# A feed-forward tail on one core: the first quantisation scale moved ahead of a barrier, the second step on x and part of the second pass moved to GpSimd

## The chip, the core and the metric

The kernel runs on one core of a Trainium2 chip. Its time is the device time of one execution in microseconds (us); several executions are made and the median is taken. A profile of one further execution gives the times of single instructions.

TensorE multiplies matrices into PSUM. VectorE (DVE), ScalarE (ACT) and GpSimd (POOL) work element by element on SBUF, VectorE and ScalarE also on PSUM. SyncE (SP) issues DMAs. Each engine works through its own queue in order and waits only on semaphores.

## The reference, cut to what matters

A token mixer and a differential attention give h, of 16 x 256 rows and 256 columns. The last part is a quantised gated feed-forward on the normalised h:

```python
def _act_fake_quant(x, clip_factor):
    scale = sigmoid(clip_factor) * max(abs(x)) / 127
    return clip(round(x / scale), -128, 127) * scale

xq = _act_fake_quant(x, clip_x[0])                    # x: 4096 rows, 256 columns
gate = xq @ weight_fake_quant(w_gate).T               # 704 hidden columns
up = xq @ weight_fake_quant(w_up).T
h2 = _act_fake_quant(silu(gate) * up, clip_down[0])   # one scale over all of it
out = h + h2 @ weight_fake_quant(w_down).T
```

Both scales are a maximum over the whole tensor. So the first pass (gate, up, product) can't begin before all of x is known, and the second (down) not before the whole first pass is over.

## The kernel before

Two blocks of instructions stand one after the other, with a barrier of all engines between them. The first holds the mixer and the attention of all 16 batches; x lies at its end turned in `x2t` (128 partitions, 2 x 4096), and VectorE has put each batch's largest absolute value into `amx` (L1625). The last batch's transposes and ScalarE's copy of them (L1177) are the last work of that block.

The second block is the feed-forward. Its 4096 rows are cut into 8 chunks (`NC`) of 512 (`CH`), its 704 hidden columns into 6 tiles (`NI`), the last of 64 rows.

First the scale: VectorE reduces `amx` to one value for each partition (`top`, L2251), TensorE turns it (`spread_top`, L2330), VectorE takes the largest (`lead`, L2245), TensorE spreads it to all partitions by a product with ones (L2332), VectorE makes the scale `scl` (L2247), its inverse `inv` (L2249) and the combined scales `sga` (L2253). Meanwhile GpSimd writes the constants and zeroes the unused half of the last hidden tile over all chunks (L2169), and ScalarE loads its Silu table.

Rounding is done in three steps: multiply by the inverse and add a large constant (`MAGIC`), which rounds; clamp from below while the constant is taken off again; clamp from above. For x, ScalarE does the first step for chunks 0 and 1 (L2193), GpSimd for chunks 2 to 7 (`magic_of`, L2173), one each chunk, ahead of that chunk's products. VectorE does the other two (`quantise`, L2257 and L2260), for chunk c + 1 just behind the first product of chunk c.

First pass, for each tile: TensorE makes gate and up into a ring of three pairs of PSUM banks (L2350); ScalarE takes Silu of gate into a ring of three buffers `sil` (L2202); for even tiles VectorE multiplies (L2279), for odd ones ScalarE copies up out (L2208) and GpSimd multiplies (L2183). A Silu waits until the product of three tiles before has read its buffer (`made`). VectorE takes the largest absolute value of half a chunk at a time (`largest`, L2270). So GpSimd's queue for a chunk is: rounding of x for the next chunk, products 1, 3 and 5.

Then the second scale is found in the same way. Second pass: ScalarE rounds `hid` (`hid_magic`, L2212), chunk 0 in two halves, the others whole, and scales down's output (`scale_down`, L2219). VectorE clamps twice (`hid_quantise`, L2304 and L2308) and adds h (`finish`, L2315). TensorE makes down (L2362, `down`) and turns it back (L2372, `turn_down`). Its order is down(0), down(1), turn(0), down(2), turn(1), and so on; VectorE's is quantise 0, 1, 2, finish 0, quantise 3, finish 1, and so on; ScalarE's is round c + 2, scale c. GpSimd is idle.

Of the kernel before, what the change touches and what calls it, by code (L numbers as in the profile page):

```python
# [204 lines left out]
def build(nc, xt, xn, wa, ba, ob, wbt, maskt, outw, lng, lnb, wq, wk, wv, wo, nw, bo, dwt,  # L205
# [3 lines left out]
    with ExitStack() as keep:  # L209
# [17 lines left out]
        sig = kept("sig", [P, 2])  # L227
        W = {n: sem(n + "_weights_loaded") for n in "mixer bias out_b out_w norm wo qkv clip".split()}
# [12 lines left out]
        s_passed = sem("passed")  # L241

# [9 lines left out]
        with ExitStack() as work:  # L252
# [107 lines left out]
            with nc.Block() as block:  # L360
# [762 lines left out]

                @block.scalar
                def _(act):
# [314 lines left out]
                    schedule(act, head, tick, tail)  # L1440

# [437 lines left out]

                @block.gpsimd  # L1880
                def _(pool):
# [11 lines left out]
                    nc.gpsimd.memset(magicp, MAGIC).then_inc(s_id, 1)  # L1893

# [217 lines left out]
        with ExitStack() as ffn:  # L2112
            def sb(name, shape, dt=F32):
# [7 lines left out]
            top = sb("top", [P, 2])  # L2121
            lead = sb("lead", [1, 2])
            row = sb("row", [1, P])
            scl = sb("scl", [P, 2])
            inv = sb("inv", [P, 2])
            magic = sb("magic", [P, 1])
            sga = sb("sga", [P, 2, NI])
# [14 lines left out]
            F = {n: sem("ffn_" + n) for n in """constants inverse_ready top_ready top_turned top_found top_spread scale_ready  # L2142
                x_magic x_floor xq_ready gate_done up_done silu_done ups_ready even_ready odd_ready hid_max chain
                hid_halved hid_magic first_clamp hq_ready down_done scaled down_turned out_ready""".split()}
# [18 lines left out]
            with nc.Block() as block:  # L2163
                @block.gpsimd
                def _(pool):
                    nc.gpsimd.memset(magic[:], MAGIC).then_inc(F["constants"], 1)
                    nc.gpsimd.memset(row[:], 1.0).then_inc(F["constants"], 1)
                    pool.wait_ge(F["constants"], 2)
                    nc.gpsimd.memset(hid[ROWS[-1]:P, NI - 1, :], 0.0).then_inc(F["constants"], 1)  # L2169

                    def magic_of(c):
                        v = x2t[:, :, cols(c)]
                        nc.gpsimd.tensor_scalar(v, v, inv[:, 0:1], MAGIC, ALU.mult, ALU.add).then_inc(F["x_magic"], 1)  # L2173

                    pool.wait_ge(F["constants"], 3)
                    pool.wait_ge(F["inverse_ready"], 1)
                    for c in range(NC):
                        if 0 < c < NC - 1:
                            magic_of(c + 1)
                        for t in range(1, NI, 2):  # L2180
# [3 lines left out]
                                                    sil[0:r, t % 3, :], ALU.mult).then_inc(F["odd_ready"], 1)  # L2184

                @block.scalar
                def _(act):
                    act.wait_ge(F["constants"], 2)
                    nc.scalar.activation(ups[:, 0, 0:1], magic[:], ACT.Silu)
                    act.wait_ge(F["inverse_ready"], 1)  # L2190
                    for c in range(2):
                        v = x2t[:, :, cols(c)]
                        nc.scalar.activation(v, v, ACT.Identity, bias=magic[:], scale=inv[:, 0:1]  # L2193
                                             ).then_inc(F["x_magic"], 1)
# [29 lines left out]
                    hid_magic(hid[:, 0:NI // 2, cols(0)], F["hid_halved"])  # L2224
                    hid_magic(hid[:, NI // 2:NI, cols(0)], F["hid_magic"])
                    hid_magic(hid[:, :, cols(1)], F["hid_magic"])
                    act.wait_ge(F["scale_ready"], 2)
                    for c in range(NC):
                        if c + 2 < NC:
                            hid_magic(hid[:, :, cols(c + 2)], F["hid_magic"])  # L2230
                        scale_down(c)

                @block.vector
                def _(ve):
                    done = [0]
# [6 lines left out]
                    def scale_of(j):  # L2242

                        ve.wait_ge(F["top_turned"], j + 1)
                        nc.vector.tensor_reduce(lead[:, j:j + 1], turned, AX.X, ALU.max).then_inc(F["top_found"], 1)  # L2245
                        ve.wait_ge(F["top_spread"], j + 1)
                        link(nc.vector.tensor_scalar(scl[:, j:j + 1], spread, sig[:, j:j + 1],  # L2247
                                                     1.0 / QMAX, ALU.mult, ALU.mult))
                        nc.vector.reciprocal(inv[:, j:j + 1], scl[:, j:j + 1]).then_inc(F["inverse_ready"], 1)  # L2249

                    nc.vector.tensor_reduce(top[:, 0:1], amx[:], AX.X, ALU.max).then_inc(F["top_ready"], 1)  # L2251
                    scale_of(0)
                    nc.vector.tensor_scalar(sga[:], sgu[:], scl[:, 0:1], None, ALU.mult).then_inc(F["scale_ready"], 1)  # L2253

                    def quantise(c):
                        ve.wait_ge(F["x_magic"], c + 1)
# [6 lines left out]
                    def largest(c, half):  # L2263

                        t = half * NI // 2
                        if c == 0:
                            ve.wait_ge(F["constants"], 3)
# [23 lines left out]
                    scale_of(1)  # L2291
                    nc.vector.tensor_scalar(sda[:], swd[:], scl[:, 1:2], None, ALU.mult).then_inc(F["scale_ready"], 1)

                    def hid_quantise(c):

                        if c >= 2:
                            ve.wait_ge(F["down_done"], c - 1)
                        n = NI // 2
                        for a, b in ((0, n), (n, NI)) if c == 0 else ((0, NI),):
                            if b < NI:  # L2300
                                ve.wait_ge(F["hid_halved"], 1)
                            else:
                                ve.wait_ge(F["hid_magic"], c + 1)
# [124 lines left out]
```

## Time and profile before

| | us |
|---|---|
| median of 3 runs (lowest, highest) | 724.21 (718.51, 724.63) |
| the profiled execution | 723.84 |
| its span | 722.1 |
| busy in the span: TensorE, VectorE, ScalarE, GpSimd | 608.0, 577.1, 382.9, 434.6 |
| block 1 ends, first matmul of the first pass, ScalarE's rounding of hid starts | 608.07, 613.20, 676.08 |
| GpSimd idle before its first product in block 1 (starts at 10.01) | 0.99 |

The span runs from the first to the last instruction; the execution's own time is 1.7 us more. In a timeline a row is: start, length, engine, line of the kernel, operation, what it writes and reads, its shape; in brackets the idle time of the engine just before and what ended it. PEld is TensorE's weight load. Where several alike follow each other (x2, x12) the length is that of the group. Starts of neighbouring VectorE rows lie a little closer than their lengths, since an instruction starts while the one before drains.

### The profile page before, as it was taken

How to read it: one execution, taken by the hardware profiler on the slowest of the kernel's cores; microseconds unless marked ns; L12 is line 12 of the kernel's file. 1: busy time of each engine (PE TensorE's matmuls, PEld its weight loads, DVE VectorE, ACT ScalarE, POOL GpSimd, SP SyncE). 2: the span in 40 equal slices, each digit the busy share in tenths (PEclk: the TensorE clock that was granted, in tenths of full speed). 3: DMA queues.
4: the chain of work that ended last, by engine and by line, in shares of the span. 5: the costliest groups of instructions: out<-in, count | busy, mean ns of one | idle time of the engine just before them, and what ended most of it. 6: DMA issues, size and time to landing. Idle time of an engine off the chain costs nothing. (4 is left out here: it accounts for less than half of the span.)

```text
span 722.1 us, 14135 instructions
## 1 busy us (share of the span) xinstructions
PE 608.0 (84%) x4483; PEld 377.7 (52%) x4490; DVE 577.1 (80%) x1051; ACT 382.9 (53%) x729; POOL 434.6 (60%) x475
## 2 busy tenths in 40 slices
PE   4366889898989999998989899998967983898397
PEld 3244646565757566665757566665644442332143
DVE  3576587898888898989898998989849665699786
ACT  1351445454555556464555556464525445688694
POOL 5222566776677768786877868786637564576100
PEclk9666899999999999999999999999989897799699
DMA  8318255252617071635437071634254200000024
GB/s 217 94 38 196 89 118 143 34 164 44 170 37 192 15 203 47 157 112 92 150 55 190 20 198 52 152 117 88 90 86 135 43 2 0 0 1 0 1 88 146
DMA packets 95461, 68.22 MB, mean 94 GB/s; under 512 B 5056, under 2 KB 95168, under 8 KB 95424
## 3 DMA queue, kind: packets, MB, share of 16 engines
q1 hardware_dynamic: 95424, 67.75, 36.8%
q8 instruction: 20, 0.33, 0.2%
q14 instruction: 17, 0.14, 0.1%
HBM read 38.11 MB, written 29.36 MB: 93 GB/s over the span
## 5 line engine op out<-in xcount | busy, mean ns | idle before, releaser
L1527 DVE TENSOR_REDUCE nm<-rg 128x2 f32<-128x512 f32 x256 | 165.9, 684 | 36.6 <-PE rg L490 34.1
L1159 ACT ACTIVATE pr<-ex 128x512 f32<-128x512 f32 x256 | 138.3, 593 | 66.2 <-PE ex L490 65.0
L1938 POOL TENSOR_TENSOR pair<-pr 128x1024 f32<-128x1024 f32 x64 | 150.4, 2357 | 21.0 <-ACT pr L1159 20.9
L490 PE MATMUL rg<-kst,qst 96*128 96x256 bf16 x512 | 94.6, 282 | 9.3 <-DVE nm L1527 4.8
L490 PE MATMUL ex<-qst,kst 98*128 98x256 bf16 x512 | 80.1, 278 | 6.2 <-DMA qst<-mrow 5.8
L490 PE MATMUL osum<-pr,vs 128*32 128x256 f32 x1024 | 76.2, 391 | 1.2 <-DVE tt L1555 1.1
L490 PEld LDWEIGHTS rg<-kst,qst 96*128 96x128 bf16 x512 | 39.2, 99 | 60.6 <-DVE nm L1527 40.0
L490 PE MATMUL gen<-ewt,ekv 128*128 128x256 f32 x256 | 64.8, 400 | 1.6 <-POOL ekv L1930 1.2
L490 PEld LDWEIGHTS ex<-qst,kst 98*128 98x128 bf16 x512 | 46.4, 98 | 29.5 <-ACT pr L1159 10.2
L1567 DVE RECIPROCAL yw<-yw 128x256 f32<-128x256 f32 x32 | 56.1, 1753 | 1.1
L490 PEld LDWEIGHTS gen<-ewt,ekv 128*128 128x128 f32 x256 | 48.6, 199 | 11.1 <-DVE rest L1578 1.5
L1952 POOL TENSOR_TENSOR spl<-rest,spl 128x512 bf16<-128x512 f32 x32 | 37.0, 1160 | 27.4 <-ACT spl L1222 27.1
L1908 POOL TENSOR_SCALAR var<-mv 128x2 f32<-128x2 f32 x48 | 9.2, 192 | 67.2 <-DVE mv L1510 66.2
L1946 POOL TENSOR_TENSOR ot<-tt 128x256 f32<-128x256 f32 x32 | 23.3, 729 | 36.7 <-DVE tt L1555 36.6
L2183 POOL TENSOR_TENSOR hid<-ups,sil 128x512 f32<-128x512 f32 (+1 forms) x24 | 30.9, 1290 | 22.6 <-ACT ups L2208 22.6
L490 PE MATMUL osum<-pair,ones 128*32 128x256 f32 x512 | 41.4, 397 | 0.3 <-DVE tt L1555 0.3
L490 PEld LDWEIGHTS osum<-pr,vs 128*32 128x32 f32 x1024 | 26.4, 110 | 28.4 <-issue 16.9
L2202 ACT ACTIVATE sil<-banks,sga 128x512 f32<-128x512 f32 (+1 forms) x48 | 32.7, 683 | 12.4 <-DVE hid L2279 7.3
L490 PE MATMUL gen<-ows,yt 128*128 128x256 f32 x128 | 33.6, 408 | 4.7 <-DVE yt L1570 4.7
L1259 ACT ACTIVATE junk<-gen 128x256 f32<-128x256 f32 x32 | 11.9, 378 | 47.1 <-PE gen L493 47.1
L1146 ACT ACTIVATE hw<-hw,shift,rst 128x256 f32<-128x256 f32 x32 | 17.5, 593 | 36.4 <-POOL shift L1915 36.4
L1897 POOL TENSOR_TENSOR rst<-var,expo 128x2 f32<-128x2 f32 x48 | 34.3, 714 | 4.0
(144 smaller groups left out, 1269.1 us busy)
## 6 DMA issues: line engine op xcount, KB each, us to landing
split_scratch<-spl SPq DMA_DIRECT2D x32, 384.0 KB, 2.9
qst<-split_scratch SPq DMA_DIRECT2D x32, 384.0 KB, 5.9
kst<-split_scratch SPq DMA_DIRECT2D x32, 384.0 KB, 7.6
split_scratch<-spl SPq DMA_DIRECT2D x32, 256.0 KB, 3.0
xts<-in_xt SPq DMA_DIRECT2D x16, 256.0 KB, 2.9
xns<-in_xn SPq DMA_DIRECT2D x16, 256.0 KB, 3.1
split_scratch<-spl SPq DMA_DIRECT2D x32, 128.0 KB, 2.0
out_h<-x2t SPq DMA_DIRECT2D x8, 512.0 KB, 2.9
```

What stands on the lines that cost most here:

```text
L490: return nc.tensor.matmul(o, a, b, start=start, stop=stop)
L1146: last = nc.scalar.activation(dst[:, i, :], src[i], ACT.Identity, bias=shift[:, which, i:i + 1], scale=rst[:, which, i:i + 1])
L1159: nc.scalar.activation(pr[:, u % 4, 2 * half:2 * half + 2, :], ex[:, half, :], ACT.Exp, scale=float(FH) ** -0.5).then_inc(S["exp_done"], 1)
L1259: nc.scalar.activation(junk[:, i, :], gen[:, bank, i * E:(i + 1) * E], ACT.Square, scale=float(E) ** -0.5, accum_out=sq[:, i:i + 1]).then_ ...
L1527: nc.vector.tensor_reduce(nm[:, b[1] % 2, j // 4 % 2, c:c + 2], rg[:, n % 2, :].rearrange("p (s k) -> p s k", s=2), AX.X, ALU.max, negate= ...
L1567: link(nc.vector.reciprocal(yw[:, c, :], yw[:, c, :]))
L1897: nc.gpsimd.tensor_tensor(dst, src, expo[:], ALU.pow).then_inc(s, 1)
L1938: nc.gpsimd.tensor_tensor(ps2[:, m % 2], pr[:, 2 * m % 4], pr[:, 2 * m % 4 + 1], ALU.add).then_inc(S["pair_ready"], 1)
L1946: nc.gpsimd.tensor_tensor(ot[:, b[1] % 2, g, :], tt[:, 0:L], tt[:, L:2 * L], ALU.add).then_inc(S["combined"], 1)
L1952: nc.gpsimd.tensor_tensor(spl[:, side, 2, :], rest[:, side, :], spl[:, side, 1, :], ALU.subtract).then_inc(S["qk_split"], 1)
L2183: nc.gpsimd.tensor_tensor(hid[0:r, t, cols(c)], ups[0:r, t // 2, :], sil[0:r, t % 3, :], ALU.mult).then_inc(F["odd_ready"], 1)
L2202: nc.scalar.activation(sil[0:r, t % 3, :], gup[0:r, t % 3, 0, :], ACT.Silu, scale=sga[0:r, 0, t:t + 1]).then_inc(F["silu_done"], 1)
```

## The change

The constants, the scales and the semaphores of the feed-forward live through both blocks. In the first block, behind everything else in each engine's queue, stand now the chain to the first scale, the rounding of x for chunk 0 (on VectorE), `sga` and a first Silu. For chunk 1 ScalarE rounds x; for chunks 2 to 7 GpSimd rounds (`round_x`) and then takes the constant off (`whole_x`), so that VectorE has one clamp of both bounds. GpSimd's queue for a chunk c is now: product 1, rounding of x for chunk c + 2, product 3, second step for c + 2, product 5. The zeroing is split: chunk 0 at the block's start, the rest behind product 1 of chunk 0.

In the second pass chunks 0 and 1 go tile by tile: VectorE rounds the first tile of chunk 0 and the first two of chunk 1, ScalarE the others, VectorE clamps each tile twice, and TensorE runs both output halves of a tile as soon as it is there. Of chunks 3 to 7 GpSimd rounds tiles 4 and 5, all five in a row once the twelve tiles are ready; ScalarE rounds the other four tiles, and does so behind `scale_down` instead of ahead of it.

```diff
+        first = kept("first_silu", [P, 1])
+        unit = kept("unit", [P, 1])
...
+                    pe.wait_ge(F["constants"], 2)
+                    pe.wait_ge(S["osum_read"], 2 * NB)
+                    pe.wait_ge(F["top_ready"], 1)
+                    nc.tensor.transpose(osum[0:1, 0, 0:P], top[:, 0:1], ident[:]).then_inc(F["top_turned"], 1)
+                    pe.wait_ge(F["top_found"], 1)
+                    mm(osum[:, 1, 0:1], row[:], lead[:, 0:1]).then_inc(F["top_spread"], 1)
...
+                    act.wait_ge(F["constants"], 2)
+                    nc.scalar.activation(first[:], magic[:], ACT.Silu)
...
+                    nc.vector.tensor_reduce(top[:, 0:1], amx[:], AX.X, ALU.max).then_inc(F["top_ready"], 1)
...
+                    nc.vector.reciprocal(inv[:, 0:1], scl[:, 0:1]).then_inc(F["inverse_ready"], 1)
+                    ve.wait_ge(F["inverse_ready"], 1)
+                    ve.wait_ge(S["x2T_copied"], CH // L)
+                    nc.vector.tensor_scalar(x2t[:, :, 0:CH], x2t[:, :, 0:CH], inv[:, 0:1], MAGIC, ALU.mult, ALU.add
+                                            ).then_inc(F["x_magic"], 1)
+                    nc.vector.tensor_scalar(sga[:], sgu[:], scl[:, 0:1], None, ALU.mult).then_inc(F["scale_ready"], 1)
...
+                    nc.gpsimd.memset(magic[:], MAGIC).then_inc(F["constants"], 1)
+                    nc.gpsimd.memset(row[:], 1.0).then_inc(F["constants"], 1)
+                    nc.gpsimd.memset(unit[:], 1.0)
...
-                    nc.gpsimd.memset(hid[ROWS[-1]:P, NI - 1, :], 0.0).then_inc(F["constants"], 1)
+                    nc.gpsimd.memset(hid[ROWS[-1]:P, NI - 1, cols(0)], 0.0).then_inc(F["constants"], 1)
...
+                    def whole_x(c):
+                        v = x2t[:, :, cols(c)]
+                        pool.wait_ge(F["x_magic"], c + 1)
+                        nc.gpsimd.tensor_scalar(v, v, unit[:], -MAGIC, ALU.mult, ALU.add).then_inc(F["x_whole"], 1)
...
                     for c in range(NC):
-                        if 0 < c < NC - 1:
-                            magic_of(c + 1)
                         for t in range(1, NI, 2):
...
+                            if c == 0 and t == 1:
+                                pool.wait_ge(F["odd_ready"], 1)
+                                nc.gpsimd.memset(hid[ROWS[-1]:P, NI - 1, CH:], 0.0).then_inc(F["constants"], 1)
+                                pool.wait_ge(F["constants"], 4)
+                            if c < NC - 2 and t < NI - 1:
+                                (round_x if t == 1 else whole_x)(c + 2)
+
+                    pool.wait_ge(F["inverse_ready"], 2)
+                    pool.wait_ge(F["tile_ready"], 2 * NI)
+                    stand(pool)
+                    for c in range(3, NC):
+                        v = hid[:, NI - 2:NI, cols(c)]
+                        nc.gpsimd.tensor_scalar(v, v, inv[:, 1:2], MAGIC, ALU.mult, ALU.add).then_inc(F["hid_magic"], 1)
...
-                    hid_magic(hid[:, 0:NI // 2, cols(0)], F["hid_halved"])
-                    hid_magic(hid[:, NI // 2:NI, cols(0)], F["hid_magic"])
-                    hid_magic(hid[:, :, cols(1)], F["hid_magic"])
+                    for t in range(1, NI):
+                        hid_magic(hid[:, t, cols(0)], F["tile_magic"])
+                    for t in range(2, NI):
+                        hid_magic(hid[:, t, cols(1)], F["tile_magic"])
+                    hid_magic(hid[:, :, cols(2)], F["rest_magic"])
                     act.wait_ge(F["scale_ready"], 2)
                     for c in range(NC):
-                        if c + 2 < NC:
-                            hid_magic(hid[:, :, cols(c + 2)], F["hid_magic"])
                         scale_down(c)
+                        if c + 3 < NC:
+                            hid_magic(hid[:, 0:NI - 2, cols(c + 3)], F["rest_magic"])
...
                     def quantise(c):
+                        if c >= 2:
+                            ve.wait_ge(F["x_whole"], c - 1)
+                            nc.vector.tensor_scalar(xq[:, :, cols(c)], x2t[:, :, cols(c)], -QMAX - 1.0, QMAX,
+                                                    ALU.max, ALU.min).then_inc(F["xq_ready"], 1)
+                            return
...
+                    def hid_tile(c, t):
+
+                        n = c * NI + t + 1
+                        v = hid[:, t, cols(c)]
+                        if t <= c:
+                            ve.wait_ge(F["inverse_ready"], 2)
+                            link(nc.vector.tensor_scalar(v, v, inv[:, 1:2], MAGIC, ALU.mult, ALU.add))
+                        else:
+                            ve.wait_ge(F["tile_magic"], c * (NI - 1) + t - c)
+                        nc.vector.tensor_scalar(hq[:, c, t], v, MAGIC - QMAX - 1.0, MAGIC, ALU.max, ALU.subtract
+                                                ).then_inc(F["tile_floor"], 1)
+                        ve.wait_ge(F["tile_floor"], n)
+                        nc.vector.tensor_scalar(hq[:, c, t], hq[:, c, t], QMAX, None, ALU.min).then_inc(F["tile_ready"], 1)
...
+                    def down_tiles(c):
+                        for t in range(NI):
+                            r = ROWS[t]
+                            pe.wait_ge(F["tile_ready"], c * NI + t + 1)
+                            for k in range(NK):
+                                last = nc.tensor.matmul(dnt[c][:, k, :], wdt[0:r, t, k * P:(k + 1) * P],
+                                                        hq[0:r, c, t, :], start=t == 0, stop=t == NI - 1)
+                        last.then_inc(F["down_done"], 1)
...
-                    down(0)
-                    for c in range(1, NC):
+                    down_tiles(0)
+                    down_tiles(1)
+                    turn_down(0)
+                    for c in range(2, NC):
                         down(c)
                         turn_down(c - 1)
```

## Rows read from the trace of the kernel before

**Rows 1.** Stretches: length, busy us of PE, PEld, DVE, ACT, POOL; clock, DMA share, GB/s.
```profile
613.00:616.00 3.00, 2.39 (x6) 1.04 (x8) 1.01 (x3) 0.70 (x2) 0.00 (x0) 0.50 0.00 0
...
629.00:632.00 3.00, 2.78 (x8) 1.04 (x8) 3.00 (x3) 1.70 (x3) 1.87 (x2) 0.50 0.03 8
...
650.00:670.00 20.00, 17.42 (x72) 5.98 (x72) 19.93 (x21) 16.72 (x28) 13.34 (x11) 1.00 0.00 1
```

**Rows 2.** Timeline around the barrier, all engines.
```profile
606.34 1.09 PE L493 MATMUL gen<-ident,x 128*128 128x128 f32 x4 [3.95 <-ACT x L1146]
...
608.33 1.28 ACT L2189 ACT_TABLE_LOAD   x1 [0.26 <-PEq L360]
...
608.61 3.51 POOL L2169 MEMSET hid<- 64x4096 f32 x1
...
608.69 0.37 PE L2330 MATMUL banks<-ident,top 128*1 128x128 f32 x1 [1.26 <-POOL row L2167]
...
610.31 0.16 DVE L2249 RECIPROCAL inv<-scl 128x1 f32<-128x1 f32 x1
610.39 1.77 DVE L2253 TENSOR_SCALAR sga<-sgu,scl 128x12 f32<-128x12 f32 x1
...
613.20 0.13 PEld L2350 LDWEIGHTS banks<-xq,wgt 128*128 128x128 bf16 x2 [3.27 <-DVE xq L2260]
```

**Rows 3.** Timeline of VectorE in one chunk of the first pass.
```profile
651.58 1.75 DVE L2270 TENSOR_REDUCE hmx<-hid 128x1 f32<-128x1536 f32 x1
...
653.89 1.06 DVE L2257 TENSOR_SCALAR xq<-x2t 128x1024 bf16<-128x1024 f32 x1
...
654.99 0.43 DVE L2260 TENSOR_SCALAR xq<-xq 128x1024 bf16<-128x1024 bf16 x1
...
655.33 0.74 DVE L2279 SCALAR_TENSOR_TENSOR hid<-banks,sga,sil 128x512 f32<-128x512 f32 x1
...
658.31 1.74 DVE L2270 TENSOR_REDUCE hmx<-hid 128x1 f32<-128x1536 f32 x1
```

**Rows 4.** Timeline of chunks 0 and 1, then GpSimd in the chunk of rows 3.
```profile
617.70 1.27 POOL L2183 TENSOR_TENSOR hid<-ups,sil 128x512 f32<-128x512 f32 x1 [5.58 <-ACT ups L2208]
...
620.51 1.27 POOL L2183 TENSOR_TENSOR hid<-ups,sil 128x512 f32<-128x512 f32 x1 [1.54 <-ACT ups L2208]
...
623.44 0.74 DVE L2279 SCALAR_TENSOR_TENSOR hid<-banks,sga,sil 128x512 f32<-128x512 f32 x1
...
624.68 2.93 POOL L2183 TENSOR_TENSOR hid<-ups,sil 128x512 f32<-128x512 f32 x2
624.74 1.75 DVE L2257 TENSOR_SCALAR xq<-x2t 128x1024 bf16<-128x1024 f32 x1 [0.56 <-POOL x2t L2173]
...
626.53 1.37 DVE L2260 TENSOR_SCALAR xq<-xq 128x1024 bf16<-128x1024 bf16 x1
...
628.61 0.72 PE L2350 MATMUL banks<-xq,wut 128*64 128x512 bf16 x2 [2.23 <-DVE hid L2279]
...
652.06 1.11 POOL L2173 TENSOR_SCALAR x2t<-x2t,inv 128x1024 f32<-128x1024 f32 x1
...
653.14 1.26 POOL L2183 TENSOR_TENSOR hid<-ups,sil 128x512 f32<-128x512 f32 x1
```

**Rows 5.** Timeline of the second pass, all engines.
```profile
676.08 8.90 ACT L2212 ACTIVATE hid<-hid,magic,inv 128x1536 f32<-128x1536 f32 x4 [5.26 <-DVE inv L2249]
...
691.43 3.07 PE L2362 MATMUL banks<-x2t,wdt 128*128 128x512 bf16 x12
...
692.78 1.75 DVE L2304 TENSOR_SCALAR x2t<-hid 128x3072 bf16<-128x3072 f32 x1
...
694.56 0.96 DVE L2308 TENSOR_SCALAR x2t<-x2t 128x3072 bf16<-128x3072 bf16 x1
695.56 1.22 DVE L2315 TENSOR_TENSOR x2t<-banks,hall 128x1024 f32<-128x1024 f32 x1
...
699.52 3.07 PE L2362 MATMUL banks<-x2t,wdt 128*128 128x512 bf16 x12
```

More of the change, by code:

```diff
@@ L2292, in _ @@
+                    for t in range(NI):
+                        hid_tile(0, t)
                     nc.vector.tensor_scalar(sda[:], swd[:], scl[:, 1:2], None, ALU.mult).then_inc(F["scale_ready"], 1)
                     def hid_quantise(c):
[L2296 to L2303, printed above, removed]
-                            last = nc.vector.tensor_scalar(hq[:, c % 2, a:b], hid[:, a:b, cols(c)],
-                                                           MAGIC - QMAX - 1.0, MAGIC, ALU.max, ALU.subtract)
@@ L2316, in finish @@
                                                 hrows[:, c * TT:(c + 1) * TT, :], ALU.add).then_inc(F["out_ready"], 1)
-                    hid_quantise(0)
-                    hid_quantise(1)
+                    for t in range(NI):
+                        hid_tile(1, t)
                     for c in range(NC):
@@ L2326, in _ @@
                 def _(pe):
-                    def spread_top(j):
-                        pe.wait_ge(F["top_ready"], j + 1)
-                        nc.tensor.transpose(turned, top[:, j:j + 1], ident[:]).then_inc(F["top_turned"], 1)
-                        pe.wait_ge(F["top_found"], j + 1)
-                        nc.tensor.matmul(spread, row[:], lead[:, j:j + 1], start=True, stop=True
-                                         ).then_inc(F["top_spread"], 1)
-                    pe.wait_ge(F["constants"], 2)
-                    spread_top(0)
                     for c in range(NC):
@@ L2352, in _ @@
                                 last_mm.then_inc(F[s], 1)
-                    spread_top(1)
+                    pe.wait_ge(F["top_ready"], 2)
+                    nc.tensor.transpose(turned, top[:, 1:2], ident[:]).then_inc(F["top_turned"], 1)
+                    pe.wait_ge(F["top_found"], 2)
+                    nc.tensor.matmul(spread, row[:], lead[:, 1:2], start=True, stop=True).then_inc(F["top_spread"], 1)
+                    def down_tiles(c):
+                        for t in range(NI):
+                            r = ROWS[t]
[4 more added lines that the diff above has]
+                        last.then_inc(F["down_done"], 1)
                     def down(c):
-                        pe.wait_ge(F["hq_ready"], c + 1)
-                        if c >= 2:
-                            pe.wait_ge(F["scaled"], c - 1)
+                        pe.wait_ge(F["hq_ready"], c - 1)
+                        pe.wait_ge(F["scaled"], c - 1)
                         for k in range(NK):
```

74 lines of the change are left out of this document (37 added, 37 removed).

## The prediction, made before the result was known

> **What bounds the kernel now.** I read the busy time of stretches first [rows 1], then the timeline around the barrier [rows 2], then VectorE and GpSimd inside one chunk of the first pass [rows 3, 4], then the second pass [rows 5]. The attention part, 608 of the 722 us, is touched only by three small memsets, so it is priced with the barrier. In the first pass VectorE is full: 19.93 of 20.00 us [rows 1]. From one largest-value reduction to the same one a chunk later is 658.31 - 651.58 = 6.73 us [rows 3], made of three products, two reductions, and quantising x: a first clamp of 1.06 (1.10 to the next start) and a second of 0.34 from start to start, 654.99 to 655.33 [rows 3]. GpSimd has three products of 1.26 and one rounding step of 1.11, 4.9 of 6.73 us [rows 4]. Between the barrier and the first matmul, 608.33 to 613.20, nothing useful runs but a serial chain [rows 2]. In the second pass all of TensorE, VectorE and ScalarE are near full: down(2) starts at 691.43, down(4) at 699.52, a pitch of 4.05 [rows 5].
>
> One thing decides this case. **VectorE and GpSimd block each other.** The first clamp starts at 653.89 while GpSimd's product runs from 653.14 to 654.40, and ends 0.55 after it [rows 3, 4]. In chunk 1 it takes 1.75 and the second clamp 1.37 beside two queued products [rows 4]. The 12-column scale at 610.39 takes 1.77, to 612.16, behind a memset that ends at 612.12 [rows 2]. So each of these VectorE instructions waits out the GpSimd instruction that runs, and GpSimd then waits for it; two products take 2.93 instead of 2.53 [rows 4]. The products and reductions of VectorE (0.74, 1.74) are not stretched.
>
> **The barrier.** Now: transposes of the last x2 end at 607.43, barrier 0.26, then from the transpose of the maxima at 608.69 to the inverse at 610.31 + 0.16 takes 1.78 [rows 2]; after it come the ScalarE rounding and two clamps, to 613.20. After: the same 1.78 chain can begin at 607.43, behind the x2 transposes on TensorE's queue, so the inverse is there at 609.2; the x rounding on VectorE costs about 0.7 (a 1024-column f32 pass, bounded by 0.55 alone and 1.06 contended), the scale 0.2 now that no memset runs; barrier 0.26, so the block starts at 610.4; clamps 0.6 and 0.45, plus up to 0.4 for the shortened memset (3.51 x 512/4096 = 0.44). The first matmul comes at 611.7: 1.5 earlier. ScalarE's 1.28 Silu table load, now in the first block, ends at 609.6, under that chain. The three extra memsets at the head of GpSimd's queue (0.1 to 0.2 each) lie in the 0.99 us that it idles before its first product there, by the table; without that cover they cost 0.4.
>
> **Chunk 0 gives it back.** The rest of the zeroing, 3.51 x 7/8 = 3.07, is now on GpSimd between its first product and everything else; the first product ended at 617.70 + 1.27 [rows 4], and ends 1.5 earlier, at 617.5. Then memset to 620.6, rounding of chunk 2 to 621.8, second product to 623.05, second step to 624.15, third product to 625.4. The second product ended at 621.78 before [rows 4]. Silu of (chunk 1, tile 0) needs its buffer, so it starts at 623.1, and the product (1,0) on VectorE at 623.85, against 623.44 before [rows 4]. The 1.5 is gone by there, and TensorE stands 2.3 idle.
>
> **Chunks 1 to 5.** Now the clamp at 624.74 waited for rounding of x and then for products, and the second clamp too, 626.53 + 1.37 [rows 4]. After, x is whole at 624.15, the only clamp waits for the third product and ends at 626.0, against 627.90: 1.9 regained. From there GpSimd is the bound: 3 x 1.26 + 2 x 1.11 + 0.55 blocked by the clamp = 6.55, say 6.6 with handovers, against 6.73; VectorE alone would need 6.73 - 0.34 = 6.39. Walked through, the product of (3,0) falls at 637.35; before it was at 639.8, two pitches ahead of the product that ends where the clamp at 653.89 starts (653.2). That is 2.4. Three chunks at 6.6 and one at 6.39 to 6.6 add 0.13 each and 0.1 to 0.3: **3.0 by the end of the first pass**. Bounds: if handovers cost 0.1 at each of five steps the pitch is 7.0 and all is lost, 0; if VectorE sets the pitch, 0.2 x 5 more, 4.0.
>
> **Second pass.** I count from T, the start of ScalarE's rounding (676.08 now). A VectorE pass of 3072 columns takes 1.75 from f32 and 0.96 in bf16, of 1024 columns 0.6 and 0.43 [rows 3, 5]; by these 512 columns take 0.43 and 0.30, and a tile 0.67, with the rounding on VectorE 1.1. ScalarE rounds 9216 columns in 8.90 [rows 5], about 0.5 to 0.7 a tile, and stays ahead. Chunk 0: 1.1 + 5 x 0.67 = 4.5; the scale 0.2; chunk 1: 2 x 1.1 + 4 x 0.67 = 4.9; so the twelfth tile is ready at T + 9.6. TensorE follows it to T + 10.1 and turns chunk 0 by T + 11.1. ScalarE's rounding of chunk 2 ends at about T + 8.7. VectorE then needs 1.7 + 0.95 for chunk 2, T + 12.3, where now down(2) starts at T + 15.35: 3.1 ahead. But this is where GpSimd lets go its five roundings of 1.11, back to back. Each goes in ahead of a clamp or under the final add (1.22, not blocked): one delays the second clamp of chunk 2 (down(2) at T + 13.3), two run under the add, the second reaching 1.05 into the first clamp of chunk 3, the fourth delays its second clamp by 1.1 (down(3) at T + 19.2), the last runs under the next add. Sum 3.2 lost of 3.4. down(4) starts at T + 23.2 against T + 23.44. **Gain 0.25**, and the pitch stays 4.05, since TensorE and VectorE hold it; taking a third of the rounding from ScalarE buys nothing. Bounds: without the blocking, 3.5; if GpSimd gets in once more, a loss of 0.9.
>
> The order at T + 9.6 is a tie. The Trainium skill (SBUF — State Buffer, "Who interferes with whom") says issue order decides: the first holds the shared port pair for its whole instruction and the second fully blocks, while a VectorE instruction with one SBUF input outside the two-port modes does not contend. By that rule the add never waits, which no row here shows beside GpSimd; and if GpSimd issues first at T + 9.6, one more 1.11 is lost and the sum is 2.2 instead of 3.3.
>
> **Sum:** 3.0 + 0.25 = 3.3 off the profiled execution (span 722.1, itself 723.84), 720.5; off the median 724.21, 720.9. I say 720.6.
>
> **Rivals.** (a) GpSimd's five roundings fall clear of the clamps, and VectorE sets the first pass: 3.3 + 3.2 = 6.5, up to 4.0 + 3.5 = 7.5 off: 716.7 to 717.7. Against: the stretched clamps [rows 4]. Chance 0.27, of it 0.18 below 717. (b) The change does not speed the first pass at all: handovers make the GpSimd pitch 6.7 or more, the zeroing costs its 1.5, and the second pass gives 0 to -0.9: 723.5 to 725. For it: GpSimd's 6.55 leaves only 0.18 to the old pitch. Chance 0.17. (c) Slower: **the clock after the 2.3 us gap of TensorE in chunk 1**. Now a gap of 2.23 at 626.4 is followed by a granted clock of 0.50, that is 1.2 GHz, from 629 to 632 [rows 1, 4]; at that level 6 matmuls took 2.39, 0.40 each [rows 1], so the 24 of a chunk need 9.6, against 6.6. My walk has some 3.4 us of it, hidden. Each further whole chunk at that level costs 3.0: one cancels the gain, two give 720.6 + 6 = 726.6, three 729.6. Against: the rows show it lifted after 3 us in the same place. Chance 0.06.
>
> A fourth, inside the range: the Trainium skill (TensorE: Matmul & The Clock Gate, "PE-mode transpose") says full rate doesn't engage for transposes. Only transposes fill T + 10.1 to T + 13.3. The rows put the idle-then-slow case at 2.23 us idle, here 3.2 with transposes in it, so down(2) would run at 1.2 GHz, 1.9 longer; VectorE's own delay to T + 19.2 covers it in my forecast, but not in (a), where it would take 1.5.
>
> The forecast itself has 0.50, with 718.5 to 722.8 as its own range. The range, 715.3 to 724.6, takes in most of (a) and (b). A measurement here tells 1% (7.2 us) from no change. Faster by over that: all that lies below 717, 0.18, and 0.02 of unknown gains. Slower: 0.03 from the far part of (c). Within: 0.77.
>
> **What would show it.** First matmul 1.5 after the change of block start (about 611.7); zeroing of 3.07 on GpSimd in chunk 0 with a Silu waiting for it; one clamp per chunk from chunk 2, stretched to about 1.1; chunk pitch 6.55 to 6.65 with GpSimd over 95% busy, against 6.39; TensorE clock 0.50 for some 3 us in chunk 1; first 12 tiles ready at T + 9.6; clamps of chunks 2 and 3 taking 1.0 to 1.1 longer than 1.75 or 0.96, each beside a GpSimd rounding; down(4) 23.2 after T; later pitch 4.05. Wrong it would be most easily in the GpSimd pitch, and in who comes first at T + 9.6.

## The result and the profile after

The changed kernel is slower: median 730.25 us of 20 executions (720.44 to 740.49) against 721.44 of 20 before (718.51 to 732.60), ratio 1.0075, 95% interval 1.0043 to 1.0106. This ratio leaves out the executions over 1.5% above the fastest of their kernel (8 of 20 after, 3 of 20 before), so the medians of all executions lie further apart, at 1.012. Forecast was 720.6, with a range of 715.3 to 724.6. The profiled execution took 724.73 (span 723.0), the third shortest of the 20. Its trace shows the cause once; that longer executions have it more often is read from one more trace of this kernel and one of its first half, below.

The attention part is the same in every kernel here but for small additions at its ends, and it ends anywhere from 601.7 to 611.5 us after the start. So I compare two stretches of each trace: from the start of VectorE's last reduction of x (L1625 before, L1647 after) to the reduction that opens the second scale ("first part"), and from there to the span's end ("second part").

| kernel | first part | second part | clamps of x over 2 us |
|---|---|---|---|
| before | 67.81 | 48.06 | none |
| changed | 69.27 | 47.31 | 5.98 |
| changed, again | 73.74 | 47.32 | 5.96, 5.47 |
| first_alone | 77.36 | 48.41 | 5.98, 5.23, 5.47 |
| second_alone | 67.81 | 47.25 | none |
| yield_clamp | 65.77 | 47.30 | 2.55 |
| self_wait | 63.88 | 47.27 | none |
| rows128 | 63.98 | 47.35 | none |
| round_last | 69.48 | 47.01 | 2.49, 4.68, 2.15 |
| zero_early | 64.98 | 47.27 | 5.54 |
| two_clamps | 69.39 | 47.29 | none |
| barrier_alone | 66.28 | 48.03 | none |
| best3 | 60.68 | 47.31 | none |
| best2 | 60.67 | 44.95 | none |

The timeline at the barrier (compare [rows 2]), with the zeroing and the Silu behind it:

```profile
606.42 0.69 DVE L1647 TENSOR_REDUCE amx<-x 128x1 f32<-128x512 f32 x1 [2.47 <-ACT x L1165]
...
609.28 0.75 DVE L1913 TENSOR_SCALAR x2t<-x2t,inv 128x1024 f32<-128x1024 f32 x1
...
610.50 1.03 DVE L2291 TENSOR_SCALAR xq<-x2t 128x1024 bf16<-128x1024 f32 x1 [0.33 <-PEq L372]
...
612.04 0.13 PEld L2390 LDWEIGHTS banks<-xq,wgt 128*128 128x128 bf16 x2 [3.34 <-DVE xq L2294]
...
617.87 3.08 POOL L2217 MEMSET hid<- 64x3584 f32 x1
...
623.49 1.27 ACT L2242 ACTIVATE sil<-banks,sga 128x512 f32<-128x512 f32 x2 [2.95 <-POOL hid L2213]
```

The first weights come 5.62 us after the start of the last reduction; before it was 613.20 - 606.23 = 6.97. So 1.35 are gained, and given back behind the zeroing: ScalarE waits 2.95 for product 3. That was forecast. What follows was not. The rows are VectorE, GpSimd, ScalarE's copy of up for product 1 and the first matmul that waits for VectorE, in chunk 1 (compare [rows 4]); "product 5" is GpSimd's product for tile 5, and so on:

```profile
624.28 0.75 DVE L2313 SCALAR_TENSOR_TENSOR hid<-banks,sga,sil 128x512 f32<-128x512 f32 x1 [2.49 <-ACT sil L2242]
624.47 2.49 POOL L2213 TENSOR_TENSOR hid<-ups,sil 64x512 f32<-64x512 f32 x2
624.65 0.69 ACT L2248 ACTIVATE ups<-banks,sga 128x512 f32<-128x512 f32 x1
624.95 5.98 DVE L2287 TENSOR_SCALAR xq<-x2t 128x1024 bf16<-128x1024 f32 x1
626.93 1.12 POOL L2200 TENSOR_SCALAR x2t<-x2t,inv 128x1024 f32<-128x1024 f32 x1
628.02 1.26 POOL L2213 TENSOR_TENSOR hid<-ups,sil 128x512 f32<-128x512 f32 x1
629.26 1.12 POOL L2205 TENSOR_SCALAR x2t<-x2t,unit 128x1024 f32<-128x1024 f32 x1
...
631.64 1.06 PE L2390 MATMUL banks<-xq,wut 128*64 128x512 bf16 x2 [4.46 <-DVE hid L2313]
...
633.50 1.26 POOL L2213 TENSOR_TENSOR hid<-ups,sil 64x512 f32<-64x512 f32 x1 [3.12 <-ACT ups L2248]
```

The clamp comes up at 624.95, inside product 5 of chunk 0 (the 64-row one). It does not get its turn when that ends (625.7), nor behind product 1, the rounding or product 3. It ends at 630.93, 0.55 after the last GpSimd instruction, at 630.38, when GpSimd has nothing ready. VectorE loses four turns running and waits out five GpSimd instructions. I call this shut out. TensorE stands 4.46 idle by it.

In chunk 4 of the same trace it is as forecast (compare [rows 3]):

```profile
648.10 2.49 POOL L2213 TENSOR_TENSOR hid<-ups,sil 64x512 f32<-64x512 f32 x2
648.49 0.69 ACT L2248 ACTIVATE ups<-banks,sga 128x512 f32<-128x512 f32 x1
649.37 0.74 DVE L2313 SCALAR_TENSOR_TENSOR hid<-banks,sga,sil 128x512 f32<-128x512 f32 x1
650.02 1.12 DVE L2287 TENSOR_SCALAR xq<-x2t 128x1024 bf16<-128x1024 f32 x1
650.58 1.55 POOL L2200 TENSOR_SCALAR x2t<-x2t,inv 128x1024 f32<-128x1024 f32 x1
...
655.70 0.74 DVE L2313 SCALAR_TENSOR_TENSOR hid<-banks,sga,sil 128x512 f32<-128x512 f32 x1
```

The clamp waits for product 1 and goes next, and the rounding takes 1.55 because it waits. The pitch is 655.70 - 649.37 = 6.33.

The second pass (compare [rows 5]):

```profile
677.73 9.29 ACT L2252 ACTIVATE hid<-hid,magic,inv 128x512 f32<-128x512 f32 x10 [5.27 <-DVE inv L2329]
...
687.40 1.75 DVE L2355 TENSOR_SCALAR x2t<-hid 128x3072 bf16<-128x3072 f32 x1
687.67 9.75 POOL L2227 TENSOR_SCALAR hid<-hid,inv 128x1024 f32<-128x1024 f32 x5 [13.87 <-DVE x2t L2343]
689.18 1.76 DVE L2358 TENSOR_SCALAR x2t<-x2t 128x3072 bf16<-128x3072 bf16 x1
691.00 3.08 PE L2413 MATMUL banks<-x2t,wdt 128*128 128x512 bf16 x12 [1.69 <-DVE x2t L2358]
...
692.00 2.65 DVE L2355 TENSOR_SCALAR x2t<-hid 128x3072 bf16<-128x3072 f32 x1
694.67 1.75 DVE L2358 TENSOR_SCALAR x2t<-x2t 128x3072 bf16<-128x3072 bf16 x1
...
700.42 3.07 PE L2413 MATMUL banks<-x2t,wdt 128*128 128x512 bf16 x12
```

VectorE comes first at T + 9.67, and three clamps are longer by 0.80, 0.90 and 0.79 than the 0.96 and 1.75 of [rows 5], each beside a GpSimd rounding. down(2) starts at T + 13.3, down(4) at T + 22.7 (T = 677.73). VectorE's final add beside a GpSimd rounding, at 690.87, took 1.21, and 1.22 where GpSimd idles.

### The profile page after: what moved, and what is told of

It is laid out like the page before. It is cut to its first block and busy times, and to the rows that moved or that the text cites. A ratio compares the mean times of both kernels' runs of the same rounds, so it can differ in the third digit from the quotient of the medians.

```text
span 723.0 us, 14180 instructions
## 1 busy us (share of the span) xinstructions
PE 610.5 (84%) x4490; PEld 379.2 (52%) x4490; DVE 583.4 (81%) x1068; ACT 378.5 (52%) x734; POOL 451.3 (62%) x488
## 5 line engine op out<-in xcount | busy, mean ns | idle before, releaser
L1978 POOL TENSOR_TENSOR pair<-pr 128x1024 f32<-128x1024 f32 x64 | 150.4, 2357 | 20.7 <-ACT pr L1178 20.6
L2213 POOL TENSOR_TENSOR hid<-ups,sil 128x512 f32<-128x512 f32 (+1 forms) x24 | 30.2, 1266 | 15.2 <-ACT ups L2248 15.2
L2390 PE MATMUL banks<-xq,wut 128*128 128x512 bf16 (+1 forms) x96 | 31.1, 408 | 7.3 <-DVE hid L2313 7.2
```

Of the source, the lines that this page charges most:

```text
L1978: nc.gpsimd.tensor_tensor(ps2[:, m % 2], pr[:, 2 * m % 4], pr[:, 2 * m % 4 + 1], ALU.add).then_inc(S["pair_ready"], 1)
L2213: nc.gpsimd.tensor_tensor(hid[0:r, t, cols(c)], ups[0:r, t // 2, :], sil[0:r, t % 3, :], ALU.mult).then_inc(F["odd_ready"], 1)
L2390: last_mm = nc.tensor.matmul(gup[0:r, t % 3, n, :], w[:, k, t * P:t * P + r], xq[:, k, cols(c)], start=k == 0, stop=k == NK - 1)
```

## The experiments

Ratios are to the kernel before, run on the same chip.

**again** runs the changed kernel unaltered.

> The changed kernel once more, unaltered, for a second profile and more runs. Theory A (starvation): VectorE's single clamp of x in chunk 1 took 5.98 us beside five GpSimd instructions that followed each other without a wait, so VectorE does not get its turn between two GpSimd instructions as the prediction had it, at least not always; how often this happens is chance. Expect again a spread of 15 us or more between executions, a ratio of 1.004 to 1.012 to the kernel before, and in the profile at least one clamp of x over 3 us. Rival B (clock): the loss is slow TensorE clock after the gap that the zeroing makes in chunk 1; expect every execution alike within a few us and clamps of 1.0 to 1.8 us, the loss standing in stretches at a granted clock of 0.50. Rival C: it is in the second pass, where GpSimd rounds five chunks in a row; expect clamps of the second pass over 4 us.

729.30 (721.18 to 734.26), ratio 1.0038 (0.9988 to 1.0088). Two clamps are shut out, in chunks 1 and 5. In chunk 5:

```profile
646.83 2.49 POOL L2213 TENSOR_TENSOR hid<-ups,sil 64x512 f32<-64x512 f32 x2
647.02 0.69 ACT L2248 ACTIVATE ups<-banks,sga 128x512 f32<-128x512 f32 x1
647.83 5.47 DVE L2287 TENSOR_SCALAR xq<-x2t 128x1024 bf16<-128x1024 f32 x1
```

The first part is 4.47 longer than in the first profile. Theory A stands, but the ratio is just under the 1.004 expected and its interval takes in 1, and the spread of 13.1 us fell short of the 15.

**yield_clamp**: GpSimd lets the clamp go first.

```diff
+                                if t == 1:
+                                    pool.wait_ge(F["xq_ready"], c + 2)
                                 (round_x if t == 1 else whole_x)(c + 2)
```

> The changed kernel with one wait more: in each chunk GpSimd starts its rounding of x only when VectorE's clamp of the next chunk is done. Work is the same. Theory A: no clamp of the first pass takes longer than 1.8 us (its own 0.6 and at most one GpSimd product of 1.26), the product of tile 2 in chunk 1 comes about 4 us earlier than in the changed kernel (630.85), and the time is 3 to 8 us below the changed kernel's, with less spread. Rival B: the gap of 2.3 us in chunk 1 and the slow clock behind it stay, so the time stays within 1 us of the changed kernel's. Rival C: the same, no change.

718.61 (716.64 to 732.00), ratio 0.9938 (0.9901 to 0.9974). The same work with one wait more is 11 us below the changed kernel's median, more than expected; the spread, 15.4, is not smaller. The clamp of chunk 1 took 2.55, not 1.8: it lost one turn still, from product 5 to product 1, and went when GpSimd waited. Chunk 1's product of tile 2 came 3.4 earlier behind the block's first clamp (16.92 against 20.35). The Silu's wait behind the zeroing stayed (3.33), and the granted clock behind it fell to 0.82 and 0.61 in the two stretches of 3 us from 619.3 on, so that gap and the clock behind it (rival B) are not the loss.

**first_alone** and **second_alone** are the two halves of the change.

> The changed kernel with the second pass of the kernel before (ScalarE rounds everything, chunk 0 in two halves, GpSimd idle). Theory A: the loss stays, ratio 1.005 to 1.012 to the kernel before, as the second pass gave some 0.7 us in the profile (down(4) starts 22.7 us after the rounding starts, 23.4 before). Rival C: the loss is gone, ratio 0.995 to 1.000.

> The kernel before with only the second pass of the change (tile by tile, GpSimd rounding two of six tiles of chunks 3 to 7). Theory A: ratio 0.997 to 1.001, since GpSimd's five roundings alternate with VectorE's clamps. Rival C: ratio 1.004 or more, with a clamp of 4 us or more in the second pass.

first_alone 729.49, ratio 1.0058 (1.0019 to 1.0098); second_alone 722.85, ratio 0.9986 (0.9951 to 1.0021). The loss is all in the first half. Its profiled execution, among that kernel's longest, has three clamps shut out and a first part of 77.36. The second half shortens its stretch by 0.8 and shuts out nothing: rival C falls.

**rows128**: product 5 over all 128 rows, nothing else moved.

```diff
-                    nc.gpsimd.memset(hid[ROWS[-1]:P, NI - 1, cols(0)], 0.0)...
+                    nc.gpsimd.memset(ups[ROWS[-1]:P, NI // 2 - 1, :], 0.0)...
...
-                            nc.gpsimd.tensor_tensor(hid[0:r, t, cols(c)], ups[0:r, t // 2, :],
-                                                    sil[0:r, t % 3, :], ALU.mult)...
+                            nc.gpsimd.tensor_tensor(hid[:, t, cols(c)], ups[:, t // 2, :],
+                                                    sil[:, t % 3, :], ALU.mult)...
```

> The changed kernel with product 5 of each chunk over 128 rows instead of 64 (the buffer behind it holds zeros in the lower half, written at the place of the first zeroing; the large zeroing stays, so the timing does not move). In three profiles so far every clamp that was shut out for 5.2 to 6.0 us came up while GpSimd was in product 5 (64 rows) with product 1 of the next chunk, the rounding, product 3 and the second step behind it; every clamp that came up in product 1 (128 rows) got in right behind it. Theory R (rows): it is the 64-row product that does not hand over. Expect the clamp of chunk 1 at 1.3 us, no clamp over 1.9, and 4 to 9 us less than the changed kernel. Theory Q (kind): GpSimd keeps its turn where a product follows a product; the clamp of chunk 1 still takes 5.9 us, time as the changed kernel's.

717.45 (714.55 to 727.01), ratio 0.9933 (0.9898 to 0.9969).

```profile
620.02 2.95 POOL L2212 TENSOR_TENSOR hid<-ups,sil 128x512 f32<-128x512 f32 x2
620.20 0.69 ACT L2247 ACTIVATE ups<-banks,sga 128x512 f32<-128x512 f32 x1
620.50 1.33 DVE L2286 TENSOR_SCALAR xq<-x2t 128x1024 bf16<-128x1024 f32 x1
...
627.48 0.72 DVE L2286 TENSOR_SCALAR xq<-x2t 128x1024 bf16<-128x1024 f32 x1
```

The clamp comes up 0.48 into product 5, exactly as in the changed kernel, and goes right behind it: 1.33 instead of 5.98. No clamp was shut out again, and 5.3 us left the first part; the time fell by more than the 4 to 9 expected. A 128-row product costs GpSimd no more than a 64-row one (in the changed kernel 16 and 8 of them, each at a mean of 1266 ns).

**round_last**: the roundings of x for chunks 3 to 7 behind product 5.

```diff
-                            if c < NC - 2 and t < NI - 1:
-                                (round_x if t == 1 else whole_x)(c + 2)
+                            if c == 0 and t == 1:
+                                round_x(2)
+                            if c < NC - 2 and t == 3:
+                                whole_x(c + 2)
+                            if c < NC - 3 and t == NI - 1:
+                                round_x(c + 3)
```

> The changed kernel with GpSimd's rounding of x moved: chunk 2's behind product 1 of chunk 0 as now, those of chunks 3 to 7 behind product 5 of the chunks 0 to 4, so that a product 5 is followed by a rounding and not by a product. Theory R: the clamp of chunk 1 comes up in product 5 and is shut out as before, 5 us or more. Theory Q: it gets in behind product 5, 1.3 us, and the time falls by 4 us or more.

728.69 (723.77 to 740.85), ratio 1.0077 (1.0040 to 1.0114). Both numbers missed: the clamp of chunk 1 took 2.49, and the next was shut out for 4.68:

```profile
629.88 1.26 POOL L2213 TENSOR_TENSOR hid<-ups,sil 64x512 f32<-64x512 f32 x1
...
631.13 1.11 POOL L2200 TENSOR_SCALAR x2t<-x2t,inv 128x1024 f32<-128x1024 f32 x1
...
631.66 4.68 DVE L2291 TENSOR_SCALAR xq<-x2t 128x1024 bf16<-128x1024 f32 x1
...
632.21 2.48 POOL L2213 TENSOR_TENSOR hid<-ups,sil 128x512 f32<-128x512 f32 x2
...
634.68 1.11 POOL L2205 TENSOR_SCALAR x2t<-x2t,unit 128x1024 f32<-128x1024 f32 x1
```

This clamp came up inside a 128-row rounding, after product 5 was over, and still lost three turns. Theory Q (a product behind a product) falls, since here a rounding stands behind; theory R as put falls too, since the 64-row instruction was done. What product 5 leaves behind can last. It does not always. In chunk 1 of the same trace the clamp missed the end of product 5 and then went behind the rounding (which ends at 625.83), though product 1 had been ready for 1.5:

```profile
623.95 2.49 DVE L2291 TENSOR_SCALAR xq<-x2t 128x1024 bf16<-128x1024 f32 x1
...
624.72 1.11 POOL L2200 TENSOR_SCALAR x2t<-x2t,inv 128x1024 f32<-128x1024 f32 x1
...
625.80 3.00 POOL L2213 TENSOR_TENSOR hid<-ups,sil 128x512 f32<-128x512 f32 x2
```

No theory here says why this one lost a single turn.

**self_wait** and the theory that came of it, S: the cores of GpSimd without rows in product 5 start the next instruction early, and from then on the two groups never stop together. In the traces so far the clamp was shut out where product 1 was ready (its up copied) 0.36 to 0.40 before product 5 ended, and got in at 0.19 or less. For 648.10 above: 648.49 + 0.69 = 649.18, product 5 ends at 649.34. For 646.83: 647.71 against 648.07.

```diff
+                            if t == NI - 1:
+                                pool.wait_ge(F["odd_ready"], of(c, t))
```

> The changed kernel with one wait more: behind each product 5 (64 rows) GpSimd waits for that product's own end before it goes on. Theory S (skew): the GpSimd cores that have no rows of product 5 start the next instruction early if it is ready, so that from then on some GpSimd core always holds the port and VectorE gets it only when GpSimd idles. In four traces the clamp was shut out when the next product was ready 0.36 us or more before product 5 ended, and got in where it was 0.16 or less. With the wait the cores start together: expect the clamp of chunk 1 at 1.3 us, none over 1.9, chunk pitch 6.35 to 6.5, ratio to the kernel before 0.992 to 0.996. Theory R (a 64-row product as such does not hand over its turn): the clamp of chunk 1, which comes up inside product 5, still misses its turn; 2.5 us or more.

718.46 (714.66 to 729.36), ratio 0.9908 (0.9864 to 0.9951).

```profile
624.99 2.94 POOL L2213 TENSOR_TENSOR hid<-ups,sil 64x512 f32<-64x512 f32 x2
625.17 0.69 ACT L2250 ACTIVATE ups<-banks,sga 128x512 f32<-128x512 f32 x1
625.47 1.33 DVE L2289 TENSOR_SCALAR xq<-x2t 128x1024 bf16<-128x1024 f32 x1
```

A clamp that comes up 0.48 into a 64-row product gets in behind it, if only GpSimd waits for its own end. All clamps of the chunks from 2 on take 0.70 to 1.33, the pitch is 6.35, the first part 63.88. One wait on itself turns the change from a loss into a gain. The ratio is a little better than expected (0.992). So are the ratios of self_wait, zero_early, two_clamps and barrier_alone, which share one set of executions of the kernel before, against what their stretches give, by 0.1 to 0.4%. That set may have been slow, and the stretches are the safer measure.

**zero_early**: the whole zeroing before GpSimd's first product.

```diff
-                    nc.gpsimd.memset(hid[ROWS[-1]:P, NI - 1, cols(0)], 0.0).then_inc(F["constants"], 1)
+                    pool.wait_ge(F["xq_ready"], 1)
+                    nc.gpsimd.memset(hid[ROWS[-1]:P, NI - 1, :], 0.0).then_inc(F["constants"], 2)
```

> The changed kernel with the whole zeroing (3.5 us) on GpSimd before its first product, in time in which it idles. Theory S: the Silu of (1,0) no longer waits 2.95 us, and in chunk 1 product 1 is not yet ready when product 5 of chunk 0 ends, so the clamp gets in; later chunks depend on the phase, since GpSimd is 95% busy: either none or one is shut out. Ratio 0.989 to 0.999. If the zeroing is not what starts the backlog: a clamp of 5 us in chunk 1 again, and 1.003 or more.

724.43 (715.36 to 735.92), ratio 0.9936 (0.9871 to 1.0001). The clamp of chunk 1 was shut out all the same, so here my expectation from S missed, though not the rule of readiness:

```profile
622.81 2.50 POOL L2214 TENSOR_TENSOR hid<-ups,sil 64x512 f32<-64x512 f32 x2
623.06 0.68 ACT L2245 ACTIVATE ups<-banks,sga 128x512 f32<-128x512 f32 x1
623.73 5.54 DVE L2284 TENSOR_SCALAR xq<-x2t 128x1024 bf16<-128x1024 f32 x1
```

Ready at 623.74, 0.33 before the end at 624.07. The zeroing does not start the trouble. Moved early it shortens the first part by 4.29 (69.27 to 64.98), with one clamp shut out in either trace. Executions differ by 20.6 us, but those of the kernel before, run beside it, by 18.6, so the spread tells nothing here.

**two_clamps**: the second step on x back on VectorE.

> The changed kernel with the second step on x back on VectorE (two clamps a chunk, GpSimd only rounds). Theory S: GpSimd has 1.1 us less in a chunk, so behind the zeroing it catches up and its next product is seldom ready before product 5 ends; at most the clamp of chunk 1 is shut out, for 4 us or less, and from chunk 3 the pitch is 6.73. Ratio 0.996 to 1.002. If the shutting out does not need a backlog, clamps of 3 us and more also in chunks 2 to 5 and a ratio over 1.004.

726.08 (721.54 to 739.92), ratio 0.9999 (0.9950 to 1.0048). Nothing was shut out, but the pitch did not come down to 6.73: both clamps wait for GpSimd in every chunk, since the rounding now stands behind product 1 and not ahead of it:

```profile
642.06 1.05 DVE L2286 TENSOR_SCALAR xq<-x2t 128x1024 bf16<-128x1024 f32 x1
643.14 1.23 DVE L2289 TENSOR_SCALAR xq<-xq 128x1024 bf16<-128x1024 bf16 x1
...
649.59 1.04 DVE L2286 TENSOR_SCALAR xq<-x2t 128x1024 bf16<-128x1024 f32 x1
```

The pitch is 7.53, and the first part 69.39 against 63.88 with one clamp and nothing shut out: moving the second step is worth 5.5 us in that order of GpSimd's queue.

**barrier_alone**: the chain, chunk 0's rounding and the table load moved, the rest as before, zeroing whole behind the first quantised chunk.

> The kernel before with the first scale, the rounding of chunk 0 and the Silu table ahead of the barrier, and GpSimd's zeroing, whole, behind the first quantised chunk; x is clamped twice on VectorE as before, second pass as before. Every theory: the first matmul of the first pass 1.1 to 1.5 us earlier behind the last reduction of x (6.97 before), nothing shut out since GpSimd has 1.8 us of idle time in a chunk; ratio 0.997 to 0.9985.

719.32 (717.06 to 725.65), ratio 0.9935 (0.9889 to 0.9982), better than expected; in the trace the first weights come 5.29 after the reduction's start (6.97 before), 1.68 earlier where 1.1 to 1.5 was expected, and the first part is shorter by 1.53, which is 0.2%. The rest of the ratio is not accounted for by the stretches.

**best3** and **best2**: rows128 without any zeroing of hid and with the wait of yield_clamp; best2 also has ScalarE do all the rounding of the second pass.

```diff
-                            if c == 0 and t == 1:
-                                pool.wait_ge(F["odd_ready"], 1)
-                                nc.gpsimd.memset(hid[ROWS[-1]:P, NI - 1, CH:], 0.0).then_inc(F["constants"], 1)
-                                pool.wait_ge(F["constants"], 4)
...
-                            hid_magic(hid[:, 0:NI - 2, cols(c + 3)], F["rest_magic"])
+                            hid_magic(hid[:, :, cols(c + 3)], F["rest_magic"])
```

> Three mends together: product 5 over 128 rows with zeros in its input, so that no zeroing of hid is needed (3.08 us of GpSimd in chunk 0 go); and GpSimd's rounding of x waits for VectorE's clamp. Second pass as in the change. Theory A: in the profile the product (1,0) comes 2.0 to 2.9 us earlier behind the block's start than in the changed kernel, where its Silu waited 2.95 us, no clamp of x over 1.9 us, and the time is 1.5 to 3 us below that of the kernel with the wait alone (718.6): ratio to the kernel before 0.988 to 0.993. If the zeroing costs nothing because the chain from it is hidden, ratio 0.993 to 0.995.

> The same, and in the second pass ScalarE does all the rounding of chunks 2 to 7 (still behind its scaling of the output), GpSimd none. By the walk of the prediction the five GpSimd roundings cost VectorE about 3.2 us in chunks 2 and 3; by the profile of the changed kernel 0.8 + 0.9 + 0.8 = 2.5. Theory: 2 to 3 us below the kernel with GpSimd's roundings. Rival: ScalarE becomes the bound (3.0 us rounding and 1.1 scaling for a pitch of 4.1, and rounding now begins behind the scaling): 0 to 1 us gain, or a loss of up to 1.

best3 717.01 (712.78 to 721.74), ratio 0.9908 (0.9872 to 0.9944), as expected; best2 711.97 (708.85 to 724.33, only 6 executions), ratio 0.9844 (0.9786 to 0.9902), the best of all. The zeroing gives 63.98 - 60.68 = 3.30, GpSimd's roundings 47.31 - 44.95 = 2.36. ScalarE, with 2.94 and 1.24 a chunk, did not become the bound. In best2:

```profile
679.06 1.75 DVE L2342 TENSOR_SCALAR x2t<-hid 128x3072 bf16<-128x3072 f32 x1
680.85 0.96 DVE L2345 TENSOR_SCALAR x2t<-x2t 128x3072 bf16<-128x3072 bf16 x1
...
681.87 3.08 PE L2400 MATMUL banks<-x2t,wdt 128*128 128x512 bf16 x12 [0.89 <-DVE x2t L2345]
```

## Why the prediction was wrong

The step that failed is the one the prediction hung everything on: "each of these VectorE instructions waits out the GpSimd instruction that runs, and GpSimd then waits for it". [Rows 2, 4] show that truly, at three places. But in each, GpSimd had nothing ready behind the instruction in question, or had it ready only just before: product 3 of chunk 1 0.10 before product 1 ended. In the kernel before, a chunk runs like this:

```profile
650.81 1.26 POOL L2183 TENSOR_TENSOR hid<-ups,sil 64x512 f32<-64x512 f32 x1 [0.83 <-ACT ups L2208]
652.06 1.11 POOL L2173 TENSOR_SCALAR x2t<-x2t,inv 128x1024 f32<-128x1024 f32 x1
...
655.44 1.27 POOL L2183 TENSOR_TENSOR hid<-ups,sil 128x512 f32<-128x512 f32 x1 [1.04 <-ACT ups L2208]
```

The 64-row product 5 and the rounding behind it are over when the clamp comes up, at 653.89 inside product 1, and behind product 1 GpSimd idles 1.04. In the changed kernel GpSimd has more to do and runs later against VectorE: in chunk 1 the clamp comes up inside product 5, with product 1 ready before that ends. Then VectorE waits for the whole unbroken chain, up to five instructions.

- **The price.** One clamp shut out: 69.27 against 63.88 without, 5.4; the second and third 4.5 and 3.6 more (traces of again and first_alone). Forecast was a clamp of about 1.1. The clamp of chunk 1 was shut out in both traces of the changed kernel, a later one in one of them; these make the loss. That they also make the spread of 20 us is not shown: the kernel before spreads by 14, and two_clamps, with nothing shut out in its trace, by 18.
- **The barrier.** 1.5 forecast, 1.35 measured; the clamp took 1.03 beside the short zeroing. Alone 1.68.
- **Chunk 0.** Right: zeroing 3.08, Silu waits 2.95, TensorE idle 1.86 (2.35 for its weights) against 2.3.
- **The first pass without the shutting out.** 3.0 forecast, 67.81 - 63.88 = 3.93 measured, at the end of its bounds (4.0). The pitch was mis-sized: 6.33 to 6.35, not 6.6. Products take 1.25 and roundings 1.09 from start to start, not 1.26 and 1.11, the clamp holds GpSimd up for 0.43, not 0.55, and nothing was lost in handovers. VectorE's own bound of 6.39 was too high, since it counted the clamp with its wait (1.10), where alone it takes 0.68.
- **The second pass.** Right in its mechanism: VectorE first at T + 9.67 (9.6), down(2) at T + 13.3 (13.3), three clamps longer by 0.8 to 0.9 (1.05 to 1.1), down(4) at T + 22.7 (23.2). 0.75 gained, not 0.25; GpSimd's part in it costs 2.36, not 3.2.
- **Rivals.** (a) needed clamps left alone and did not happen. (b) gave 723.5 to 725, by handovers, which cost nothing. (c), the clock, had in its far end of 729.6 the number nearest to the result, but by luck: its gap was not the cause. In the changed kernel the granted clock stayed at 1.00 from 624 to 630, behind the gap that the zeroing makes. It was 0.52 from 630 to 633, 0.50 to 636 and 0.84 to 639, behind the 4.46 that TensorE idled for the shut-out clamp. So the slow clock is here a consequence. And yield_clamp and self_wait keep the gap behind the zeroing, with a lowered clock behind it, and are faster than the kernel before. Of the 5.39 that one shut-out clamp costs, its own length makes 5.98 - 1.33 = 4.65, which leaves at most 0.7 for the slow clock, by this estimate. The fourth case did not come: down(2), behind transposes alone, took 3.08 at a granted clock of 1.00 (and its price was 12 x 0.40 - 3.07 = 1.7, not 1.9). The missing rival was that VectorE could lose more than one turn.

By the Trainium skill (SBUF — State Buffer, "Who interferes with whom") the second to issue blocks until the first finishes. The clamp of 5.98 shows more: it was second to product 5 and first to the four after it. Here the measurement decides. The Trainium skill (Perfetto Trace Analysis, "GPSIMD Engine Instruction") also says that the cores of GpSimd are not synchronised with each other except inside an instruction's own code. That is what theory S rests on beside the runs.

**Shown:** the shutting out needs a 64-row product followed at once by a ready instruction (rows128 takes away the first, self_wait the second, and none of their twelve clamps from chunk 2 on takes over 1.33, with the first coming up 0.48 into product 5 as before); it can last beyond that product (round_last); it makes the loss (self_wait 0.9908 against 1.0075). **Inferred only:** that the cores run apart. No record shows a single core, and the clamp of 2.49 in round_last does not fit the theory as put. That readiness decides is read from 17 clamps in the traces of the changed kernel (two), first_alone and zero_early, not tried: seven were shut out with product 1 ready 0.33 to 0.40 before product 5 ended, ten were not at 0.19 or less. But the seven all came up inside product 5, and eight of the ten in product 1, so where the clamp comes up is not told apart from readiness. Also open is why barrier_alone's ratio is better than its stretches.

## What to carry to other kernels

Before moving work to GpSimd, look at which VectorE instructions beside it wait for GpSimd, and count on the wait being as long as GpSimd's unbroken chain, not one instruction. An instruction on part of the rows in such a chain should cover all of them, or be followed by a wait for its own end. And a profile of a kernel whose executions spread by 20 us is one draw: take a second before explaining it.

## What the runs showed of the hardware

- After a 64-row GpSimd product whose follower was ready 0.33 us or more before its end, a VectorE tensor_scalar lost up to four turns (5.98, 5.96, 5.54, 5.47, 5.23 us; in round_last 4.68, with three lost, but once 2.49, with one). In rows128 and self_wait it took 0.70 to 1.33.
- Where every GpSimd instruction of the chain covered 128 rows, VectorE got its turn at the end of the first, between roundings of the same kind too (second pass: 0.80, 0.90, 0.79 of waiting).
- VectorE's add of one SBUF and one PSUM input did not wait beside a GpSimd rounding (1.21 us, 1.22 without).
- A GpSimd product of 64 rows by 512 takes as long as one of 128 rows (1.25 from start to start), so zeros in the unused rows of its input are cheaper than 3.08 us of zeroing its output.
